# Scores by pairs of heads over all keys, 12 ticks behind their guards, with two sums over keys at a time

## The diff under test

The scores of a quad start 12 ticks after its first guards instead of 16. The front stage has 4 ticks less, and the last 4 guards of a quad, with what else stood in those ticks, are made beside scores; the fillers of ticks 12, 13 and 14 go. A quad's tiles are taken as 2 heads over all 4 tiles of keys, then the other 2 heads. There are 16 tiles of exponentials instead of 8; the 8 new ones lie over `vals_lo`, and for the last quad over half of `k_a` and `k_b`. The sums over keys come in twos, after ticks 13 and 1, instead of one each after ticks 7, 9, 15 and 1. The guards of the main attention move from ticks 1, 3, 5, 7 of the last quad to 4, 6, 8, 10.

```diff
+        def sb_twice(name, shape, dt, over, over_shape):
+            at = nc.sbuf_base
+            return sb(name, shape, dt), nc.alloc_sbuf_tensor_at(over, over_shape, F32, offset=at)
...
-        k_a = sb("k_a", [P, 2 * QH, S], FR)
-        k_b = sb("k_b", [P, 2 * QH, S], FR)
+        k_a, over_a = sb_twice("k_a", [P, 2 * QH, S], FR, "over_a", [P, QH, S])
+        k_b, over_b = sb_twice("k_b", [P, 2 * QH, S], FR, "over_b", [P, QH, S])
...
-        vals_lo = sb("vals_lo", [P, E, P], FR)
+        vals_lo, over_vals = sb_twice("vals_lo", [P, E, P], FR, "over_vals", [P, 2 * T, S])
...
-        FIRST, LAST = 6, 18
+        FIRST, LEAD, LAST = 6, 12, 18
...
         def tile_of(n):
-            half, i = n // 8, n % 8
-            return 2 * (i // 4) + i % 2, 2 * half + i // 2 % 2
-        def steps_of(q, n):
-            return [(r, m) for r, m in ((q, n + TICKS), (q + 1, n), (q + 2, n - TICKS))
-                    if 0 <= r < NQ and -FIRST <= m < LAST]
-        front_steps = range(-FIRST, TICKS)
+            pair, i = n // (2 * T), n % (2 * T)
+            return 2 * pair + i % 2, i // 2
+        def steps_at(k):
+            return [(r, k + LEAD - TICKS * r) for r in range(NQ) if -FIRST <= k + LEAD - TICKS * r < LAST]
+        front_steps = range(-FIRST, LEAD)
...
         BESIDE_FRONT = {"q1": -6, "w1": -2, "q2": -2, "q3": 0, "xnT": 0, "main2": 3, "ka": 5, "v": 7, "y": 8, "kb": 9,
-                        "vm0": 11, "vm1": 15}
+                        "vm0": 11, "vm1": 14}
...
         def main_guard_at(q, n):
-            return {1: 0, 3: 1, 5: 2, 7: 3}.get(n) if q == NQ - 1 else None
-        MAIN_ROW = 10
+            return {4: 0, 6: 1, 8: 2, 10: 3}.get(n) if q == NQ - 1 else None
+        MAIN_ROW = 12
+        def attends_at(k):
+            q, n = divmod(k, TICKS)
+            return {1: (T * q - 2, T * q - 1) if q else (), 13: (T * q, T * q + 1)}.get(n, ())
...
-        def pslot(jb, g):
-            return jb % 2 * QH + g
+        def prob_of(q, jb, g):
+            n = 2 * jb + g % 2
+            if g < 2:
+                return prob[:, n, :]
+            if q < NQ - 1:
+                return over_vals[:, n, :]
+            return (over_a, over_b)[n // QH][:, n % QH, :]
...
# TensorE
             for q in range(NQ):
                 for n in range(TICKS):
                     score(q, n)
-                    if n in (1, 7, 9, 15):
-                        m = T * q + {1: -1, 7: 0, 9: 1, 15: 2}[n]
-                        if m >= 0:
-                            attend(m)
+                    for m in attends_at(TICKS * q + n):
+                        attend(m)
                     if n == 4 and q >= 1:
                         heads_out(q - 1)
-                    ready(q, n)
+                    ready(TICKS * q + n)
+                    if q == 0:
+                        beside(n + LEAD)
...
+            attend(NQ * T - 2)
             attend(NQ * T - 1)
...
# VectorE and GpSimd, ahead of the low part of a chunk of the values
+                if c >= NCHUNK:
+                    wait("pv_done", T * (NQ - 1))
...
# ScalarE
                     wait("score_ps", k + 1)
-                    if k >= PROBS and n % 8 in (0, 2):
-                        wait("pv_done", T * q + jb - 1)
-                    eng.activation(prob[:, pslot(jb, g), :], score_bank(k)[0], ACT.Exp, scale=HEAD_SCALE)\
+                    if k == 2:
+                        wait("bias_done", 1)
+                    if q >= 1 and n in (0, 2, 4, 6):
+                        wait("pv_done", T * (q - 1) + jb + 1)
+                    eng.activation(prob_of(q, jb, g), score_bank(k)[0], ACT.Exp, scale=HEAD_SCALE)\
                         .then_inc(s["exp_done"], 1)
```

More of the change, by code:

```diff
@@ L320, in main_guard_at @@
         def main_guard_at(q, n):
-            return {1: 0, 3: 1, 5: 2, 7: 3}.get(n) if q == NQ - 1 else None
-        MAIN_ROW = 10
+            return {4: 0, 6: 1, 8: 2, 10: 3}.get(n) if q == NQ - 1 else None
[3 more added lines that the diff above has]
+            return {1: (T * q - 2, T * q - 1) if q else (), 13: (T * q, T * q + 1)}.get(n, ())
         def free_after(h):
             q = h // QH - 2
-            return TICKS * q + (TICKS - 4 if h % QH < 2 else TICKS) if q >= 0 else 0
+            return TICKS * q + (TICKS // 2 if h % QH < 2 else TICKS) if q >= 0 else 0
         def slot(h):
@@ L474, in row, with moves @@
                 eng.dma_start(rows.bitcast(F32), rowmaxT[:, p, :].bitcast(F32)).then_inc(s_row[p % SLOTS], 16)
-            def moves(q, n):
-                for r, m in steps_of(q, n):
+            def moves(k):
+                q, n = divmod(k, TICKS)
+                for r, m in steps_at(k):
                     for pair, at in ((0, -4), (1, 2)):
@@ L490, in moves @@
                     chunk(c + STAGE)
-            for n in front_steps:
-                moves(-1, n)
-                if n == 10:
+            for m in front_steps:
+                moves(m - LEAD)
+                if m == 10:
                     quad_rows(1)
-                if n == 12:
+                if m == 11:
                     for c in range(STAGE):
@@ L500, in _ @@
                 for n in range(TICKS):
-                    moves(q, n)
+                    moves(TICKS * q + n)
                     if q == NQ - 1 and n == MAIN_ROW + 2:
@@ L514, in _ @@
             eng.wait_ge(s["gate_spilled"], 16)
-            eng.wait_ge(s["score_ps"], NQ * TICKS)
+            eng.wait_ge(s["pv_done"], NQ * T)
             for e in range(STORED, E, SENT):
@@ L628, in row, with ready @@
                     .then_inc(s["maxT_ps"], 1)
-            def ready(q, n):
-                for r, m in steps_of(q, n):
+            def ready(k):
+                for r, m in steps_at(k):
                     h = turn_at(m)
@@ L643, in score @@
                 k, h, keys_at = TICKS * q + n, QH * q + g, slice(jb * P, (jb + 1) * P)
-                if n in (0, 4):
-                    p = 2 * q + n // 4
+                if n in (0, 2 * T):
+                    p = 2 * q + n // (2 * T)
                     wait("u_lo_done", 2 * p + 2)
@@ L662, in attend @@
                 q, jb = m // T, m % T
-                wait("exp_done", TICKS * q + jb // 2 * 8 + (6, 8)[jb % 2])
+                wait("exp_done", TICKS * q + 2 * T + 2 * jb + 2)
                 if m == 0:
@@ L670, in attend @@
                     c = (QH * q + g) * (HD + 1)
-                    i = mm(acc[32 * g:32 * g + 32, :], vhead[:, jb, c:c + 32], prob[:, pslot(jb, g), :],
+                    i = mm(acc[32 * g:32 * g + 32, :], vhead[:, jb, c:c + 32], prob_of(q, jb, g),
                            start=jb == 0, stop=jb == T - 1)
@@ L710, in main_values, with beside @@
                 i.then_inc(s["vm_ps"], 1)
[L712 to L716, removed]
+            def beside(n):
                 for piece in at_front(n):
@@ L731, in _ @@
                         main_values(int(piece[2]))
+            for n in front_steps:
+                ready(n - LEAD)
+                if n in FILL:
+                    wait("turn_q_done", NQ)
+                    mm(ps_score[:, 1, :], k_a[:, 0, 0:P], k_a[:, 0, :], start=True, stop=True)
+                beside(n)
             for q in range(NQ):
@@ L976, in _ @@
             for n in front_steps:
-                ready(-1, n)
+                ready(n - LEAD)
                 for piece in at_front(n):
@@ L1257, in _ @@
                         eng.activation(oT[:, :], acc, ACT.Copy).then_inc(s["oT_done"], 1)
-                    ready(q, n)
+                    ready(k)
+                    if q == 0:
+                        beside(n + LEAD)
                     c = chunk_at(q, n)
@@ L1368, in _ @@
             for n in front_steps:
-                ready(-1, n)
-                if n == 12:
+                ready(n - LEAD)
+                if n == 8:
                     wait("late_in", 16)
```

## The program it belongs to

```python
# s: one head of width 256 ("main attention"), f32
w = softmax((qr @ kr.T + qi @ ki.T) / sqrt(128)); s = concat(w @ vr, w @ vi) @ Wo.T + bo
# f: 16 heads of width 8 with relative positions, then 32 experts, top 4
xf = layernorm(xn) * ln1_g + ln1_b
q, k, v = xf @ wq, xf @ wk, xf @ wv                  # 16 heads x 8
p = pe @ wp                                          # sinusoids of the lag i - j
att = softmax((q . k  +  q . p[i - j]) / sqrt(8))
src = xn + (att @ v) @ wo
x2 = layernorm(src) * ln2_g + ln2_b
gate = top4(sigmoid(x2 @ sel_w))
f = src + sum_e gate_e * relu(x2 @ keys_e) @ values_e
```

## The kernel as it stood

| | |
|---|---|
| device time, median of 3 runs | 187.73 us (186.77 to 188.61) |
| the profiled execution, own time | 187.35 us |
| its span on the slowest core | 185.6 us |
| spans of the 8 cores | 178.2 to 185.6 us |
| PE busy | 171.6 us (92% of the span) |
| DVE busy | 127.1 us (69%) |
| ACT busy | 100.0 us (54%) |
| POOL busy | 90.1 us (49%) |
| PE's part of the chain that ended last | 81% |

### One profiled run, no edit

The page is one execution under the profiler, slowest core; times in us unless marked ns, Lnnn a source line. Parts: engine busy times, 40 slices in busy tenths (PEclk is TensorE's granted clock), DMA queues, the critical chain, the costliest instruction groups (busy, mean ns, idle before and its releaser), DMA issues.

```text
span 185.6 us, 2366 instructions; the slowest of 8 cores (178.2 to 185.6 us)
## 1 busy us (share of the span) xinstructions
PE 171.6 (92%) x760; PEld 109.5 (59%) x760; DVE 127.1 (69%) x249; ACT 100.0 (54%) x189; POOL 90.1 (49%) x81
## 2 busy tenths in 40 slices
PE   6779999969999999999999999999995999999970
PEld 2535576537545464554554644778882788888850
DVE  2665796785959688786969895274725986599015
ACT  3241536655756756576767767344754447287030
POOL 0510853482674758484662130061006899999201
PEclk9999996997999999999999999999999999999998
DMA  5952100034011110203020345100007898000001
GB/s 187 260 170 114 42 25 0 6 83 154 25 59 46 60 47 7 81 15 107 2 82 7 109 120 166 57 0 0 5 14 218 309 399 293 26 4 2 0 0 57
DMA packets 6677, 15.57 MB, mean 84 GB/s; under 512 B 964, under 2 KB 1544, under 8 KB 6664
## 3 DMA queue, kind: packets, MB, share of 16 engines
q1 hardware_dynamic: 6232, 13.98, 23.4%
q10 hardware_dynamic: 432, 1.44, 2.6%
HBM read 13.61 MB, written 0.85 MB: 78 GB/s over the span
## 4 chain that ended last, share of the span: by engine, by line
PE 81%; DMA 7%; DVE 4%; ACT 3%; issue 2%; POOL 1%; SPq 0%; DVEq 0%; ACTq 0%
PE ps_guard L616 10%; PE ps_acc L671 9%; PE ps_score L657 7%; PE ps_score L658 7%; PE ps_turn L603 5%; PE ps_acc L864 4%; PE ps_acc L862 4%; PE ps_acc L861 4%; DMA k_b<-spill_gate 4%; DMA first_pack<-in_first 3%; PE ps_guard L782 2%; PE ps_turn L838 2%; PE ps_turn L844 2%; PE ps_score L838 2%; PE ps_turn L839 2%
## 5 line engine op out<-in xcount | busy, mean ns | idle before, releaser
L965 DVE TENSOR_REDUCE rowmax<-ps_guard 128x1 f32<-128x512 f32 x64 | 43.0, 687 | 14.7 <-PE ps_guard L616 14.4
L1253 ACT ACTIVATE prob<-ps_score 128x512 f32<-128x512 f32 x56 | 32.9, 597 | 17.8 <-PE ps_score L658 15.9
L616 PE MATMUL ps_guard<-k_a,u_a 128*128 128x512 f32 x64 | 30.1, 473 | 1.8 <-issue 0.9
L1346 POOL TENSOR_TENSOR u_b<-rot_a,u_a 78x512 fp32r<-78x512 f32 x16 | 20.5, 1282 | 22.1 <-ACT u_a L1190 22.1
L1334 POOL TENSOR_TENSOR rot_a<-rot_a,rot_b 128x512 f32<-128x512 f32 x16 | 20.5, 1279 | 17.3 <-DVE rot_b L961 17.2
L657 PE MATMUL ps_score<-u_a,k_a 128*128 128x512 f32 x56 | 23.5, 420 | 0.0
L1392 POOL TENSOR_TENSOR u_b<-prob,u_a 128x512 fp32r<-128x512 f32 x12 | 15.3, 1292 | 16.1 <-ACT u_a L1298 15.8
L658 PE MATMUL ps_score<-u_b,k_b 107*128 107x512 f32 x56 | 22.5, 401 | 0.0
L616 PEld LDWEIGHTS ps_guard<-k_a,u_a 128*128 128x128 f32 x64 | 12.6, 196 | 16.6 <-DVE rowmax L965 8.7
L671 PE MATMUL ps_acc<-prob,vhead 128*32 128x512 f32 x128 | 16.9, 605 | 0.0
L657 PEld LDWEIGHTS ps_score<-u_a,k_a 128*128 128x128 f32 x56 | 10.9, 194 | 3.7 <-ACT prob L1253 1.6
(11 more groups left out here) (239 smaller groups left out, 340.8 us busy)
## 6 DMA issues: line engine op xcount, KB each, us to landing
k_b<-spill_gate SPq DMA_DIRECT2D x6, 512.0 KB, 6.7
k_a<-spill_gate SPq DMA_DIRECT2D x5, 512.0 KB, 9.9
stage<-in_keys SPq DMA_DIRECT2D x8, 256.0 KB, 2.7
stage<-in_values SPq DMA_DIRECT2D x8, 256.0 KB, 2.8
u_b<-u_a SPq DMA_DIRECT2D x8, 112.0 KB
prob<-in_main SPq DMA_DIRECT2D x1, 643.0 KB, 11.3
prob<-in_key_tables ACTq DMA_DIRECT2D x1, 512.0 KB, 6.6
tables_pack<-in_tables ACTq DMA_DIRECT2D x1, 512.0 KB, 11.6
```

Source lines behind the costliest of these rows:

```text
L616: mm(ps_guard[:, n % 2, :], u_a[:, slot(h), ib * P:(ib + 1) * P], k_a[:, slot(h), :], start=True, stop=True).then_inc(s["guard_ps"], 1)
L965: eng.tensor_reduce(rowmax[:, n // TICKS, n % TICKS:n % TICKS + 1], ps_guard[:, n % 2, :], X, ALU.max)\
L1253: eng.activation(prob[:, pslot(jb, g), :], score_bank(k)[0], ACT.Exp, scale=HEAD_SCALE)\
L1346: eng.tensor_tensor(u_b[0:D, slot(h), :], rot_a[0:D, h % 2, :], u_a[0:D, slot(h), :].bitcast(F32), ALU.subtract).then_inc(s["u_lo_done"], 1)
```

## Measured

Slower: a run takes 2.5% more time than it did.

The changed kernel takes 192.45 us (median of 4 runs, 192.18 to 192.68) against 188.17 us (186.77 to 190.79) of the kernel before on the same chips: ratio 1.0253, 95% interval 1.0164 to 1.0342. It is slower by 4.3 us, where 185.8 us and rather a gain were forecast. The profiled execution took 192.18 us, its slowest core spans 190.4 us.

The account below looks back on a forecast made before the run. TensorE was taken to bound the kernel from the end of the front to the last sums. 187.7 - 3.4 (front) - 1.5 (sums) + 1.5 (small waits) + 1.6 (last quad) = 185.9; predicted 185.8 us, between 183.4 and 188.2.

Parts of the forecast that it names:

- The front's gain: End of the front stage: fifth score starts near 42.0 us instead of 47.2; after work left for later, net 3.4 us less.
- work put off: Four guards and a turn left from the front for later, about 1.7 us.
- The wait for the row of the last two heads: Last quad: three guards queue behind the split of the main queries, so TensorE waits for this row, 1.6 us more.
- The saving of the sums: Sums over keys taken in twos: some 0.2 us of change-over saved with each of 7 blocks, 1.5 us less.
- The small waits of three quads: Three quads: VectorE starved by blocks of sums, small waits at turns, transposes waiting for the row copy; 1.5 us more.
- strongest rival: Every quad: VectorE becomes the bound, sum blocks lost whole, last row late; 189.0 us; slower by over 1% had 0.13.
- the price of the first cast: Last quad: first cast in the split of the main queries, beginning at 99.89, taken as 1.22 us.

## Afterwards

### Why the prediction was wrong

**The measured outcome and its main cause.** The kernel became 4.3 us slower, where 1.8 us of gain were forecast. At full clock the front is 3.6 us shorter and what follows is 7.0 us longer: first guard to last sums takes 93.3 us instead of 89.8. The main cause is that TensorE, which had waited 0.2 us in all between first score and last sums, now waits 4.8 us there, and 4.4 of them for VectorE; 3.1 us stand in the last quad at two small transposes. One takes the row maxima of the last two heads (1.3 us), one the row of the main attention (1.8 us). Both waits were taken away by experiment, all but 0.3 us of the first. With the transpose of the main attention's row moved by one tick, behind two sums over keys, first score to last sums fell from 79.2 to 77.2 us. With the order on TensorE kept, but VectorE's splits put later or on other engines, it fell from 79.2 to 76.9 us. With the lead of 16 ticks and the old places of the main guards put back, and that row behind the sums, it fell to 72.4 us, against 72.2 of the kernel before.

**The front's gain was the step that failed by most.** The forecast took the fifth score to start 5.2 us sooner, less 1.7 us of work put off, and kept 3.4 us (the difference is 3.5). For the time before, it took 10.2 us up to the fifth score off the slowest core, where the granted clock was 0.50 from 41 to 44 us; the same matmuls take 7.7 us on a core with a clock of 1.00 (33.84 to 41.51 us on core 0). For the time after, it took 5.0 us at full clock from first to fifth score, and that came true (4.97). So a low clock of one core was counted as a gain of the change. On cores at full clock, first guard to fifth score takes 19.0 us instead of 21.4 (22.5 on one of the four before): the gain is 2.4 us, not 5.2. The work put off was sized well: four guards at 0.24 us each and a turn at 0.8, so 0.7 us are left of the 3.4.

Four of the eight cores had a low clock at some time from 24 to 33 us in the profiled execution before, two after; on the slowest core after, the clock was 0.50 (1.2 GHz) from 30 to 36 us, and the front took 18.7 us there instead of 14.0. Other cores ran the same front at full clock, so the program alone does not fix it; whether the change makes it rarer or more frequent was not tested.

**The wait for the main attention's row was missing from the sum.** It is 1.8 us, the largest single wait, and 2.0 us with the slower step behind it. Two things make it. On VectorE, the guards of the main attention come later in the quad than before, so that a chunk of the values is split ahead of the last maximum: that maximum starts 1.6 us after its guard's matmul has ended (113.70 against 112.11 on the slowest core). And TensorE arrives earlier, since no sum stands any more between the last main guard and the transpose: 1.3 us of work instead of 2.9. The three guards of heads that moved into the quad do not act on this wait, as VectorE had been idle for 1.68 us before the first maximum of the main attention. With the lead of 16 put back and the row still ahead of the sums, the wait was 1.1 us; with sums one at a time, one of them just ahead, it was 0.6; behind two sums it was nil.

**The wait for the row of the last two heads had the right size, by another cause.** The forecast said that three guards would queue behind the split of the main queries and that TensorE would wait 1.6 us for the row. TensorE waited 1.3 us, and 1.5 with the step behind. But VectorE had caught up after that split: it waited 0.25 us for the guard before the last. The last maximum stood behind a chunk of the keys, split in 1.1 us, which the forecast did not name. That the size came out is luck in part.

**The saving of the sums was under-sized, and then eaten by waits.** Forecast: 0.2 us for each of seven pairs, 1.5 us. A single sum adds 1.20 us to TensorE's time, a pair 2.05, so a pair saves 0.35 us, 2.4 us by this price; over the whole stage the sums and their change-overs take 2.1 us less. With lead and main row as good as before, the new order still took 72.4 us against 72.2. Most of what ate the saving is seen there: with the slower steps behind them, the waits for guards' maxima cost 1.3 us more than before and the row of the last two heads 0.7.

**The small waits of three quads were under-sized.** Forecast 1.5 us. Measured are 1.3 us for guards, and 2.35 us more than before with the slower steps around these waits; ahead of each of two transposes of a finished quad it takes 0.52 us instead of 0.24. Together this is 2.9 us. Another 0.4 us, for an exponential, lies before the fifth score. Taking the sums one by one again removed 0.4 us of the waits for guards and cost the change-overs: 79.4 us, no gain.

The forecast's strongest rival, VectorE as the bound of every quad, had the right side and in the main the wrong place: the second and third quads lost 0.6 and 1.8 us, of which 0.8 us in the third is a turn put off into it, while the last lost 4.6 us. Its price of 189.0 us was not added up: 4 to 5 us lost against 4.9 saved give 186.8 to 187.8, and the rest stood for a lower clock that it did not size.

**The sum with measured sizes.** From the first guard on, at full clock: front -0.7 us (forecast -3.4), sums -2.1 (-1.5), small waits +2.9 (+1.5), the row of the last two heads +1.5 (+1.6), the row of the main attention +2.0 (0). That is +3.6 us, where 93.3 less 89.8 is 3.5. It lies inside the interval of the measured 4.3 us (3.1 to 6.4). What makes the slowest core lose 0.8 us more than this was not isolated: which core meets a low clock, and the first guard's start, which differs by over 2 us among the cores of either kernel, can play into it, and its cause stays open. The kernel with the lead of 16 and the old places of the main guards put back (73.8 us from first score to last sums) splits the loss: the shorter lead, with a front shorter by 3.6 us (17.67 to 14.06 on core 4) and a following stage longer by 5.4 us, costs 1.8 us; the rest of the change costs 1.6 us, and 1.4 us of them went when the main row was moved behind the sums.

### What to carry to other kernels

When work moves from a stage where a second engine sets the pace into one where TensorE does, write out the second engine's queue tick by tick, and look at each place where TensorE takes a small result from it, and at what stands just ahead of that result: a transpose of a few columns, behind a split that nobody was waiting for, held up an engine that had been busy all the time. Where one item of several microseconds (here the sums) is moved, ask which late result it used to cover; a consumer moved by one tick, behind it, was worth 2.0 us. And read a stage's length off several cores with their clocks, not off the slowest one: here a gain of 2.4 us was taken for 5.2.

### What the runs showed of the hardware

Going between full-width matmuls and sums with 32 output columns costs about 0.1 us each way: score to sum 0.33 us and guard to score behind it 0.34 us, where matmuls of the same kind follow at 0.235 us. This is a part of what joining sums saves: of 0.35 us for a pair, 0.2 are one change-over less there and back, and 0.15 lie in the sums themselves (1.85 us for two, 1.00 for one). The Trainium skill, on the page "TensorEngine Tiling (Array Packing)", section "Key Properties", says that a change of the tiling mode drains TensorE; the trace agrees with a cost of that 0.1 us. The same 0.1 us is seen behind a wait, without any change of width, so these rows do not tell a drain by the mode from a pipeline that ran empty.

A cast of VectorE, 128 by 512 from one tile of on-chip memory (SBUF) to another, takes 0.42 us, but 0.91 us at 112.14 in the timeline of the slowest core after, where it ends 0.28 us after a GpSimd subtraction that began first:

```profile
112.14 0.91 DVE L1002 CAST vals_hi<-stage 128x512 fp32r<-128x512 f32 x1
111.48 1.29 POOL L1378 TENSOR_TENSOR vals_lo<-stage,vals_hi 128x512 fp32r<-128x512 f32 x1 [1.99 <-ACT vals_hi L1224]
```

In the kernel before (core 5), the one at 106.14 us took 1.41 us beside such a subtraction of 1.29 us that started at 105.97. The 1.22 us that the forecast read as the price of the first cast was this too: after the change the same cast took 0.42 us. The Trainium skill, on the page "SBUF — State Buffer", section "Who interferes with whom", states that copies and casts of VectorE can share a pair of ports with GpSimd which one instruction holds to its end; these rows agree. By the difference of 0.91 and 0.42 us, an estimate, it made the last maximum of the main attention 0.5 us later on that core.

The granted clock differs between cores that run the same program at the same time. Two cores of the execution after the change, each from 30 to 36 us, the slowest core (core 2) and core 4:

```profile
30.00:36.00 6.00, 6.00 (x18) 4.22 (x18) 3.96 (x6) 3.09 (x6) 3.02 (x4) 0.50 0.00 1
```

```profile
30.00:36.00 6.00, 5.72 (x24) 3.44 (x23) 5.00 (x9) 4.58 (x12) 3.75 (x5) 1.00 0.09 24
```

Both are busy nearly all the time, and the first runs at 0.50 of the full clock, 1.2 GHz, with 18 matmuls instead of 24. In the 6 us before, its clock was 0.86 with TensorE busy for 5.87 us.
